# A top-2 mixture of experts on one core: routed experts in three float32r products, results stored in slot order and gathered at the end

**Trace summary.** One profiled execution on the slowest core, in us unless ns is written; L12 is line 12 of the kernel. 1 busy time (PEld: TensorE's weight loads), 2 busy tenths in 40 slices (PEclk: granted clock), 3 DMA queues, 4 the chain that ended last, 5 costly groups with the idle time before them and its releaser, 6 DMA issues.

```text
span 989.0 us, 13786 instructions
## 1 busy us (share of the span) xinstructions
PE 910.7 (92%) x4568; PEld 691.1 (70%) x4569; DVE 629.9 (64%) x1335; ACT 365.7 (37%) x777; POOL 502.9 (51%) x639
## 2 busy tenths in 40 slices
PE   3899999999999999999999999699979999999960
PEld 2668768768768768768767767578857777777750
DVE  5577777777777777777776767679522332333695
ACT  2622622622622622632532532371123333333232
POOL 1257257257257257257257247301347777777366
PEclk9999999999999999999999999899999999999995
DMA  8200000000000000000000011151322223323684
GB/s 268 86 1 1 1 1 1 1 1 1 1 1 1 1 1 1 1 1 1 1 1 1 1 30 37 59 149 43 149 86 102 101 102 102 104 101 101 232 250 151
DMA packets 36789, 56.13 MB, mean 57 GB/s; under 512 B 4647, under 2 KB 27015, under 8 KB 36479
## 3 DMA queue, kind: packets, MB, share of 16 engines
q1 hardware_dynamic: 26843, 31.98, 10.1%
q0 software_dynamic: 7056, 19.28, 5.9%
q10 hardware_dynamic: 2836, 4.18, 1.2%
HBM read 34.98 MB, written 20.45 MB: 56 GB/s over the span
## 4 chain that ended last, share of the span: by engine, by line
PE 82%; DVE 11%; ACT 3%; DMA 1%; issue 1%; POOL 1%; SPq 0%; POOLq 0%; DVEq 0%
PE W L725 9%; PE W L452 8%; PE W L453 6%; PE W L454 6%; PE Y L567 6%; PE W L590 6%; PE O L590 5%; PE Y L778 3%; PE O L778 3%; PE I L547 3%; PE O L439 3%; PE W L439 3%; PE X L445 2%; PE X L532 2%; ACT ynT L1296 2%; DVE acc L1205 2%
## 5 line engine op out<-in xcount | busy, mean ns | idle before, releaser
L926 DVE TENSOR_TENSOR_SCAN mid<-X,ident 128x512 f32<-128x512 f32 x64 | 78.3, 1224 | 48.8 <-PE X L532 48.8
L725 PE MATMUL W<-w_s,he_sh 128*128 x300 | 101.4, 460 | 1.7 <-ACT he_sh L1382 1.7
L1524 POOL DMA_INDIRECT xl<-normed_x,gidx x75 | 73.8, 984 | 31.6 <-issue 20.4
L1538 POOL DMA_INDIRECT routed_y<-ob,sidx x72 | 71.3, 991 | 27.0 <-issue 19.2
L1163 DVE TENSOR_TENSOR he_sh<-he_sh,W 128x176 f32<-128x176 f32 x74 | 25.0, 338 | 87.9 <-ACT he_sh L1373 84.3
L452 PE MATMUL W<-split_h,split_w 128*128 128x512 f32 x176 | 77.2, 438 | 3.3 <-ACT split_h L1261 3.3
L1483 POOL TENSOR_TENSOR S<-S,dec 128x512 f32<-128x512 f32 x32 | 33.3, 1041 | 77.4 <-PE I L547 77.4
L725 PEld LDWEIGHTS W<-w_s,he_sh 128*128 128x128 f32 x300 | 56.6, 190 | 22.2 <-issue 2.4
L1303 ACT ACTIVATE ygn<-yg 128x512 f32<-128x512 f32 x32 | 20.2, 631 | 139.1 <-POOL yg L1493 139.1
L453 PE MATMUL W<-split_h,split_w 128*128 128x512 f32 x176 | 69.9, 397 | 0.0
L454 PE MATMUL W<-split_h,split_w 128*128 128x512 f32 x176 | 69.2, 393 | 0.0
(11 more groups left out here) (280 smaller groups left out, 2251.8 us busy)
## 6 DMA issues: line engine op xcount, KB each, us to landing
yl<-routed_y SPq DMA_DIRECT2D x32, 256.0 KB, 3.6
xa<-x SPq DMA_DIRECT2D x8, 512.0 KB, 3.6
out<-xa SPq DMA_DIRECT2D x32, 128.0 KB, 3.2
w_s<-w SPq DMA_DIRECT2D x1, 2816.0 KB, 9.7
shared_y<-yst SPq DMA_DIRECT2D x10, 256.0 KB, 2.1
sl<-shared_y SPq DMA_DIRECT2D x20, 128.0 KB, 3.8
normed_x<-v SPq DMA_DIRECT2D x4, 512.0 KB, 2.9
normed_x<-hs_sh SPq DMA_DIRECT2D x4, 512.0 KB, 2.8
```

What stands on the lines that cost most here:

```text
L725: mm = pe.matmul(bk[:, 0:w], xT[:, k, :], w12_s[:, k, cols], start=(k == 0), stop=(k == KD - 1))
L926: dve.tensor_tensor_scan(L[:, h, :], X[(h + 1) % 2][:, :], ident4[:, :, :].rearrange("p c t -> p (c t)"), 0.0, ALU.mult, ALU.add).then_inc ...
L1524: pool.indirect_dma_start(xl[:, n % XL, :], None, xn_dram, column(gidx, min(n, SJ - 1))).then_inc(s_g[n % XL], 16)
L1538: pool.indirect_dma_start(yr_dram, column(sidx, n), ob[:, n % 4, :], None).then_inc(s_sc[n % 4], 16)
```

**Old kernel.**

- median of 3 runs: 993.34 us (991.17 to 994.22)
- the profiled execution: 990.82 us, its span 989.0 us
- busy in the span: PE 910.7 us, DVE 629.9, POOL 502.9, ACT 365.7
- chain that ended last: PE 82%, DVE 11%, ACT 3%, DMA 1%, issue 1%, POOL 1%
- granted PE clock: 0.93 from 600 to 640 us, 1.00 from 700 to 960 us, 0.54 after that
- third weight product of the routed tiles (L778): first 737.9 us, last 916.5 us
- PE busy, 720 to 740 us: 14.85 us of 20
- the last stage, 916 to 989 us: POOL adds the residual: 32 at 825 ns; ACT norms: 32 at 590 ns

**Computes.**

```python
logits = xf @ gate_w.T
probs = softmax(logits)
topk_p, topk_i = top_k(probs, 2)
comb = (one_hot(topk_i, 8) * topk_p[..., None]).sum(axis=1)
h1 = einsum('nc,eic->eni', xf, w1)      # 8 experts, 176 wide
h2 = einsum('nc,eic->eni', xf, w2)
h = silu(h1) * h2
eo = einsum('eni,eci->enc', h, w3)
y = einsum('enc,ne->nc', eo, comb)
sh = silu(xf @ sw1.T) * (xf @ sw2.T) @ sw3.T
return y + sh                           # then: x + layernorm(y + sh), xf = layernorm(x)
```

**Patch.**

- The routed products: each operand is held as a high part (float32r) and the rest (the value minus the high part), and a product is made of three float32r matmuls. ACT makes the high part of `xsT` and `heT`, DVE the rest (`x_low`, `h_low`). Both parts of the expert weights are made in the first stage, one expert per block (ACT a copy, POOL a subtraction), stored to DRAM and loaded again ahead of the routed stage.
- The residual goes to DRAM (`residual`), and is loaded again in the last stage.
- Results of slot tile n are stored by SP as a plain transfer to rows 128n to 128n+127 of `routed_y`. In the last stage POOL gathers the two rows of each token, two indirect transfers for each of the 32 tiles, once all stores have landed.
- Four instead of five shared blocks (`HB`) come ahead of the routed stage, four behind it.
- In the last stage DVE adds the residual and makes the shifts of the norm (both were POOL's); `acc` has 12 buffers instead of 8.

```diff
+            def parts3(bk, parts):
+                for k, (a, a_lo, b, b_lo) in enumerate(parts):
+                    pe.matmul(bk, a, b, start=(k == 0), stop=False)
+                    pe.matmul(bk, a, b_lo, start=False, stop=False)
+                    mm = pe.matmul(bk, a_lo, b, start=False, stop=(k == len(parts) - 1))
+                return mm
+            def first(e, n, q):
+                pe.wait_ge(xlo_ready, n + 1)
+                cols = bass.ds(e * (2 * EI), 2 * EI)
+                x_ = xsT[:, q % 2]
+                parts3(W[q % 2][:, 0:2 * EI], [(x_[:, 0, k * P:(k + 1) * P], x_[:, 1, k * P:(k + 1) * P],
+                                                w12_r[:, 0, k, cols], w12_r[:, 1, k, cols]) for k in range(KD)]).then_inc(h12_done, 1)
+            def second(e, a):
+                h_ = heT[:, a]
...
+                parts3(YO[a][:, 0:DM], [(h_[:, 0, k * P:(k + 1) * P], h_[:, 1, k * P:(k + 1) * P],
+                                         w3e(w3_hi, k), w3e(w3_lo, k)) for k in range(2)]).then_inc(ry_done, 1)
 # DVE, routed stage
+            def x_low(n, a):
+                dve.wait_ge(xt_ready, n + 1)
+                dve.tensor_tensor(xsT[:, a, 1, :], I[:, 0:DM], xsT[:, a, 0, :].bitcast(F32), ALU.subtract).then_inc(xlo_ready, 1)
+            def h_low(n, a):
+                dve.wait_ge(het_ready, n + 1)
+                dve.tensor_tensor(heT[:, a, 1, :], X[a][0:EK, 0:2 * P], heT[:, a, 0, :].bitcast(F32), ALU.subtract).then_inc(hlo_ready, 1)
+            def four_tiles(j, begun, last):
+                for q in range(4):
                     n = j * 4 + q
+                    if not last or q + 2 < 4:
+                        dve.wait_ge(het_done, n + 1)
+                        gate(n + 2, q % 2)
+                    if not last:
+                        x_low(n + 4, q % 2)
+                    if not last or q + 1 < 4:
+                        h_low(n + 1, (q + 1) % 2)
                     dve.wait_ge(ry_done, n + 1)
...
 # first stage, in each block: ACT after the Gelu, POOL after second_scales(i)
+                act.activation(wp_hi[0:EK, 0:2 * DM], wp_lo[0:EK, 0:2 * DM].bitcast(F32), ACT.Copy).then_inc(wph_ready, 1)
+                act.activation(wp_hi[:, 2 * DM:], wp_lo[:, 2 * DM:].bitcast(F32), ACT.Copy).then_inc(wph_ready, 1)
...
+                pool.wait_ge(wph_ready, 2 * i + 2)
+                pool.tensor_tensor(wp_lo[0:EK, 0:2 * DM], wp_lo[0:EK, 0:2 * DM].bitcast(F32), wp_hi[0:EK, 0:2 * DM].bitcast(F32),
+                                   ALU.subtract).then_inc(wpl_ready, 1)
+                pool.tensor_tensor(wp_lo[:, 2 * DM:], wp_lo[:, 2 * DM:].bitcast(F32), wp_hi[:, 2 * DM:].bitcast(F32),
+                                   ALU.subtract).then_inc(wpl_ready, 1)
 # SP: plain stores of the results
+            for n in range(SJ):
+                sp.wait_ge(y_used, n + 3)
+                sp.dma_start(yr_dram[n * P:(n + 1) * P, :], ob[:, n % 4, :]).then_inc(s_sc[n % 4], 16)
 # POOL: no scatters, and the last stage
-                pool.wait_ge(y_used, n + 3)
-                pool.indirect_dma_start(yr_dram, column(sidx, n), ob[:, n % 4, :], None).then_inc(s_sc[n % 4], 16)
...
+            def gather_results(s):
+                k, t = s % YL, late_tile(s)
+                if s >= YL:
+                    pool.wait_ge(mixed, s - YL + 1)
+                for c in range(2):
+                    pool.indirect_dma_start(yl[:, k, c * DM:(c + 1) * DM], None, yr_dram,
+                                            column(pos[:, c, :], t)).then_inc(s_g[k], 16)
...
+            for landed in s_sc:
+                pool.wait_ge(landed, 16 * (SJ // 4))
+            for s in range(NT):
+                gather_results(s)
+                if s >= 5 and s % CH == 1:
+                    last_scales((s - 5) // CH)
+            last_scales(NT // CH - 1)
 # DVE: the last stage
+            def last_adds(g):
+                dve.wait_ge(s_xr[g % 2], 64 * (g // 2 + 1))
+                for s in range(g * CH, (g + 1) * CH):
+                    dve.wait_ge(nrm_ready, s + 1)
+                    dve.tensor_tensor(acc[:, s % AL, :], acc[:, s % AL, :], xr[:, s % YL, :], ALU.add).then_inc(out_ready, 1)
...
-        HB = 5
+        HB = 4
```

More of the change, by code:

```diff
@@ L31 @@
 SH = 2 * SI + NE
-XL, YL = 8, 8
+XL, YL, AL = 8, 8, 12
 KT1 = 16
@@ L109, in build, with under @@
         at = [2 * KD * sum(SPLIT[:q]) for q in range(len(SPLIT) + 1)]
+        def under(names):
+            made = {}
+            with ExitStack() as scope:
+                for name, shape, dt in names:
+                    made[name] = scope.enter_context(nc.sbuf_tensor(name, shape, dt))
+            return made
+        XA = under([("xa", [P, NT, DM], F32), ("wp_hi", [P, 2 * DM + KD * 2 * EI], F32R)])
+        xa, wp_hi = XA["xa"], XA["wp_hi"]
+        RB = under([("one_s", [P, 2, KT1, P], BF16), ("one_j", [P, 2, KT1, SJ], BF16), ("val_j", [P, 2, KT1, 2, SJ], BF16),
+                    *((f"RT{q}", [P, NT * NE], F32) for q in range(8)), *((f"RC{q}", [P, NT * NE], F32) for q in range(5)),
+                    ("grid", [P, SJ * NE], F32), ("posf", [P, 2, NT], F32), ("pj", [P, 2, 2 * NT], I32),
+                    ("pjb", [P, 2, 2 * NT], BF16), ("iota_b", [P, P], BF16), ("val_b", [P, 2, 2, NT], BF16),
+                    ("dst", [P, 4, SJ], F32), ("dsi", [P, 2, SJ], I32)])
+        DB = under([("xl", [P, XL, DM], F32), ("xsT", [P, 2 * 2 * KD * P], F32R), ("heT", [EK, 2 * 2 * 2 * P], F32R),
+                    ("hs_", [P, 2, EI], F32), ("he", [P, 2, EI], F32), ("past_ranks", [P, 704], F32),
+                    ("sl", [P, YL, DM], F32), ("xr", [P, YL, DM], F32)])
+        low = sb("low", [P, 10240])
+        one_s, one_j, val_j, posf, pj, pjb, iota_b, val_b, dst, dsi = (
+            RB[name] for name in ("one_s", "one_j", "val_j", "posf", "pj", "pjb", "iota_b", "val_b", "dst", "dsi"))
+        RT = [RB[f"RT{q}"][:] for q in range(8)]
+        RC = [RB[f"RC{q}"][:] for q in range(5)]
+        grid = RB["grid"][:]
+        xl, hs_, he, sl, xr = (DB[name] for name in ("xl", "hs_", "he", "sl", "xr"))
+        xsT = DB["xsT"][:].rearrange("p (a h n) -> p a h n", a=2, h=2)
+        heT = DB["heT"][:].rearrange("p (a h n) -> p a h n", a=2, h=2)
         first_part = ctx.enter_context(ExitStack())
@@ L217, in build @@
         fr = {n: turned(ctx, n) for n in range(HB, NB)}
-        for n in (1, 2, 3, 4, 0):
+        for n in (3, 2, 1, 0):
             fr[n] = turned(halved, n)
         halved.close()
-        w12_s = sb("w12_s", [P, KD, NE * 2 * EI])
-        xl = sb("xl", [P, XL, DM])
-        ob = sb("ob", [P, 4, DM])
[L225 to L251, removed]
+        late_part = ctx.enter_context(ExitStack())
+        yl = late_part.enter_context(nc.sbuf_tensor("yl", [P, YL, 2 * DM], F32))
+        acc = late_part.enter_context(nc.sbuf_tensor("acc", [P, AL, DM], F32))
+        late_part.close()
+        w12_r = sb("w12_r", [P, 2 * KD * NE * 2 * EI], F32R)[:].rearrange("p (a k n) -> p a k n", a=2, k=KD)
+        ob = sb("ob", [P, 4, DM])
+        st5 = sb("st5", [P, AL, 6])
+        mv5 = sb("mv5", [P, AL, 2])
+        r5 = sb("r5", [P, AL // CH, 3, 4])
         W = [bank(f"W{k}") for k in range(3)]
@@ L267, in build @@
         s_xn = [sem(f"s_xn{b}") for b in range(2)]
-        s_out = sem("s_out")
+        s_out = [sem(f"s_out{k}") for k in range(AL // CH)]
+        s_xr = [sem(f"s_xr{k}") for k in range(YL // CH)]
+        s_sl = [sem(f"s_sl{k}") for k in range(YL // 2)]
+        x1_ready, s_x1, s_wp, wph_ready, wpl_ready, s_wps = (
+            sem("x1_ready"), sem("s_x1"), sem("s_wp"), sem("wph_ready"), sem("wpl_ready"), sem("s_wps"))
+        xlo_ready, hlo_ready = sem("xlo_ready"), sem("hlo_ready")
         dve_step, pool_step = sem("dve_step"), sem("pool_step")
@@ L312, in build @@
         s_sc = [sem(f"s_sc{k}") for k in range(4)]
-        s_yl = [sem(f"s_yl{k}") for k in range(YL)]
-        mixed, mv_done, sc5_ready, nrm_ready, out_ready = (
-            sem("mixed"), sem("mv_done"), sem("sc5_ready"),
+        mixed, mv_done, r5_ready, sc5_ready, nrm_ready, out_ready = (
+            sem("mixed"), sem("mv_done"), sem("r5_ready"), sem("sc5_ready"),
             sem("nrm_ready"), sem("out_ready"))
@@ L340, in from_store, with results_landed, shared_landed @@
             return late(s) < HB * CH
-        def loads_landed(s):
-            return 16 * sum(1 + from_store(r) for r in range(s % YL, s + 1, YL))
+        def results_landed(s):
+            return 16 * (SJ // XL) + 32 * (s // YL + 1)
+        def shared_landed(s):
+            return 16 * sum(2 * from_store(r) for r in range(s // 2 * 2 % YL, s + 1, YL))
         block = ctx.enter_context(nc.Block())
@@ L355, in _, with load_parts, store_parts, store_x1 @@
                 sp.wait_ge(s_x, i * 16 + 16)
+            w12_d = w12.rearrange("(k p) n -> p k n", p=P)
+            w3_d = w3[SI:, :].rearrange("(k p) n -> p k n", p=EK)
+            W3C = 2 * DM
+            def load_parts(e):
```

(177 more changed lines are left out.)

187 lines of the change are left out of this document (94 added, 93 removed).

**After the run.** The kernel now needs 1.1% more time.

The kernel takes 1003.19 us (median of 4 runs, 1002.32 to 1004.35) against 993.73 us before (median of 4 runs, 991.17 to 994.22); the ratio is 1.0108 with a 95% interval of 1.0087 to 1.0129. It is 9.5 us slower, where 14 us faster were forecast. The profiled execution has a span of 1001.2 us, 12.2 us more than the span of before, so its stages show where the time went.

The account below looks back on a forecast made before the run. The prediction took TensorE to bound the routed stage and POOL's uncovered gathers to lengthen the last; 993 - 29 - 7 + 17 + 6 = 980 us. It predicted 979 us, 80% range 960 to 1000, faster 0.74.

Parts of the forecast that it names:

- the size of the last stage: Last stage: 64 uncovered gathers and eight powers 75 to 85 us, plus 3 and 9 us; about 90 instead of 73, 17 more.
- the unlikely way: Strongest opposing case: gathers 1.3 us each with issue gaps, weight split 2.5 us every block; about 1002 us; slower given 0.18.
- VectorE comes to about as much as POOL: Last stage: VectorE, with the final adds beside 32 mixes at 0.63 us a step, takes about as long as POOL.
- the routed stage: Routed stage: three float32r products replace each float32 one, 2.1 us a tile instead of 2.5; 72 times 0.4, 29 us less.
- POOL waited for nothing that mattered: Routed stage before the change: TensorE bounds it, busy all 20.00 us; POOL has 15.27 us of work and no wait that matters.
- ahead of the routed stage: Before the routed stage: a shared block of about 12 us moves behind it, TensorE idles some 5 us longer; net 7 less.
- the weight split: First stage: POOL splits expert weights, about 2.6 us in each of eight blocks, mostly absorbed; 6 us more.

**Why the prediction was wrong.**

**The main cause of the outcome.** The change moves the second indirect transfer of a routed tile out of a stage where TensorE worked beside it into a last stage where nothing covers it: 72 scatters go, 64 gathers come. There POOL runs the gathers one after the other, 1.25 us from start to start, with seven pairs of scales between them: 93.7 us of a stage of 107.9, where the old one took 72.1. That is 35.8 us lost at the end against 25.6 us won in the routed stage. With plain loads in place of the gathers (which leaves out the choice of rows) and output stores issued earlier the kernel took 976.3 us instead of 1003.2; with the gathers kept and only the eight scales taken off POOL (VectorE makes them, the power left out) it took 991.5 us.

**The step that failed: the size of the last stage.** The prediction named the mechanism, POOL's gathers uncovered after the last store. It priced gathers and powers at 75 to 85 us, plus 3 us ahead and 9 us behind, and put 90 us into its sum, the low end; measured were 93.7, 2.9 and 11.3, together 107.9. The 90 leave 78 us for gathers and powers. Less 8.4 us for eight powers of 1.05 that is 70 us, or 1.09 us a gather. Measured were 81.4 us for the 64 gathers (the run without scales on POOL) and 12.3 us for the scales between them. So the gathers were put 12 us too low, the scales 4 and the chain behind the last gather 2, which is the miss of 18.

The gather is the term that was mis-sized most: 0.98 us, from which the prediction started, is the busy time of one. Start to start it is 1.25 us, because 0.30 us of issue stand ahead of each. The row that the prediction rested on had it beside the 984 ns: 20.4 us of idle time by "issue" for 75 gathers, 0.27 us each. With 1.25 us a gather the prediction's own sum gives 80 + 8.4 + 3 + 9, about 100 us for the stage, and a kernel of about 990 us (an estimate). The prediction did name 1.3 us a gather, but as the unlikely way.

In the routed stage before, the issue time was easy to take for slack, because PE was full and POOL showed 15.27 us of 20. In truth POOL was full as well, with 16 transfers of 1.28 us: from 740 to 916 us its idle time before the change was 37.5 us of issue and 8.1 us of waits for others, 3.7 of these ahead of the first scatter.

The prediction also said that VectorE comes to about as much as POOL. It had 66 us of work in the stage and waited 30.5 us for gathered rows. With the gathers replaced and the output stores issued earlier the stage took 81.5 us. One part of the difference is the mix, priced at 0.63 us a step: it took 0.63 us before, in a stage where POOL added the residual, and 0.48 us after, where POOL adds nothing. Why was not tried.

By the Trainium skill, page "Perfetto Trace Analysis", section "DMA Instruction — SWDGE (GPSIMD)", the record of such an instruction ends when the descriptors are made, not when the data have moved. The trace agrees: a record is 0.95 us long, while the rows land 2.7 us after issue. Neither of the two holds the 0.30 us that stand between two records here.

**Right, but for a reason half seen: the routed stage.** Forecast were 2.1 us a tile and 29 us less; measured 2.15 us a tile, and 25.6 us less to the last copy. Three float32r products cost nearly what was said. In the trace their records follow each other at 0.164 us with 352 columns and at 0.117 us with 256, so 6 of each are 1.69 us of the 2.15. With one float32 product in their place, and the plain stores kept, a tile took 2.45 us; by the same 0.46 us for the rest the float32 products are 1.99 us (an estimate). So TensorE gained 0.30 us a tile, not the 0.4 of the forecast, and 0.06 us came from POOL. But the prediction said that POOL waited for nothing that mattered, and took the scatters' leaving as no part of the gain. With the scatters put back the kernel took 1027.7 us, with one float32 product 1024.4 us, against 1003.2 with both changes. The copies of the results took 172.8 and 173.9 us in these runs, 152.5 with both changes and 177.9 before: with either half undone four fifths of the gain are gone.

**Right way, half the size: ahead of the routed stage.** 7 us less were forecast, as a shared block of about 12 us leaves but uncovers the making of the indices; it was 3.5 us less. PE was busy for 9.96 us from 720 to 740 us, where it had been for 14.85, the 5 us more of standing still that were forecast. Some of the rest may go with the clock: from 640 to 650 us the granted clock was 0.51, the lower of its two levels (1.2 GHz), after a stretch of 10 us in which PE had been busy for 5.21; before the change the clock was 0.92 from 640 to 650 us. No run separates that part, and the cause of the missing 3.5 us stays open.

**Right: the first stage.** 6 us were put on the weight split, and the stage ends 5.5 us later. POOL's two subtractions took 1.29 and 1.67 us in each of the eight blocks, 3.0 us and not 2.6, 24 us in all, so that most of it was absorbed, as the prediction said. The split is on the chain that ended last in every one of the eight blocks. Of PE's waits one is new, that on ACT's `ygn`, once in each block and 3.1 us in all, and `ygn` waits for POOL; the first wait of PE is 0.8 us longer than before. A run without the split was not made.

**All three misses point the same way.** The routed stage won 3.4 us less than forecast, the part ahead of it 3.5 us less, and the last stage lost 18.8 us more. Without the last one the span would have been 6.6 us shorter than before instead of 12.2 us longer.

**A bound below the gathers.** With all gathers gone the kernel took 987.8 us and not the 976 that VectorE's 66 us of work and its waits were expected to allow, because four groups of tiles waited 3.5 to 6.4 us each, 19 us in all, for output stores that SP issues eight tiles late. Issuing them five tiles late gave 976.3 us. By the program, part of that bound came with the plain loads, which put further waits into SP's program ahead of the stores of two of the four groups. Where the gathers stay, only the other two groups wait: 3.8 us in the changed kernel, 6.8 us with the scales taken off POOL. Whether the earlier store helps while the gathers remain was not tried; VectorE waits 30.5 us for gathered rows there, so little is to be expected.

**What to carry to other kernels.**

Price a serial instruction by the distance from start to start, busy time plus its "issue" gap, never by the mean duration: here an engine that showed 15 us busy in 20 was full. When a transfer is moved out of a stage, ask what covered it there and what covers it in its new place; here the same kind of transfer cost a few us in all beside TensorE's float32 products, and 1.25 us apiece at the end. When two engines reach the same time per tile, both have to be relieved before the gain shows. Look for a stage's new bound right behind the one removed, and ask whether the experiment itself brought it in.

**What the runs showed of the hardware that was not expected.**

- A gather of 128 rows of 1 KB cost POOL 1.25 us from start to start in the last stage (0.95 us busy, 0.30 us of issue); 64 of them with nothing between took 81.4 us. In the routed stage, gathers and scatters in turn, they were 0.97 and 0.99 us busy with the same 0.30 us ahead. A plain transfer of the same 128 KB took SP's queue 0.32 to 0.43 us.
- Float32r products of 352 columns followed each other at 0.164 us, those of 256 columns at 0.117 us, though a weight load's record lasts 0.19 us; PE's weight-load side was busy for 18.76 us of 20.
- The power of a 128x4 tile took POOL 1.05 us, as long as its product of 128x512 (1.04 us). In the last stage a pair of scales, the power and the small operation ahead of it, lengthened POOL's program by 1.8 us (12.3 us for seven, waits included).
- VectorE's second mixing step of 128x256 took 0.63 us on average before, where POOL added the residual in the same stage, and 0.48 us after, where it did not.
